# Layer stage: spectral products between those of attention and GCN, second norm in the next turn, norms in halves

## What was changed

In the layer stage the lists are put in another order. TensorE: vg, g, y, m, o, w, a, u, b, c, d. VectorE: the addition of u to x, the second norm's statistics and its scale move from pair t-1 to pair t-2, that is into the next turn, behind the work on vg; the first norm's statistics stand apart from the addition of o, behind the work on w. ScalarE: g ahead of y, and each norm is applied per lane, with m's or d's step between the halves. The additions get semaphores of their own (`oadd`, `uadd`), and the products that overwrite those PSUM buffers wait for them and no longer for the statistics. In vg the wait for d's reading stands ahead of the second half (t = 1) alone. Some start-up semaphores are merged, in the eigenvector stage as well (`steps_kept` goes into `found`). No product, copy or reduction is added or dropped.

```diff
--- before.py
+++ after.py
@@ -749,7 +749,7 @@
...
@@ -1381,12 +1381,12 @@
     x, big = T["x"], T["big"]
 
     names = ["vg", "va", "y", "yk", "o", "var1", "sd1", "scale1", "h1", "g", "gk", "m", "mk", "w", "wk", "u", "var2", "sd2", "scale2", "h2",
-             "a", "ak", "b", "bk", "c", "ck", "d", "dk"]
+             "a", "ak", "b", "bk", "c", "ck", "d", "dk", "oadd", "uadd"]
     S = {n: sem(f"p5_{n}") for n in names}
-    step = sem("p5_step"); hot_ready = sem("p5_hot"); upper = sem("p5_upper"); cut = sem("p5_cut"); x_kept = sem("p5_x_kept")
+    step = sem("p5_step"); upper = sem("p5_upper"); cut = sem("p5_cut"); x_kept = sem("p5_x_kept")
 
     DTr = sb("DTr", [P, E], F32R)
-    biasr = sb("biasr", [BR, P], F32R); sumr = sb("sumr", [BR, CH], F32R); bias_step = sem("p5_bias")
+    biasr = sb("biasr", [BR, P], F32R); sumr = sb("sumr", [BR, CH], F32R); ready = sem("p5_ready")
     V = [[sb(f"V{part}{l}", [P, CH], F32R) for part in ("hi", "lo")] for l in range(PAIR)]
 
     outer, middle = B[:PAIR], B[PAIR:]
@@ -1398,13 +1398,15 @@
         def _(v):
             link = Link(v, step)
 
-            def residual(k, done, banks, n):
+            def residual(k, done, banks):
 
                 for l in range(PAIR):
                     v.wait_ge(S[done], mark(k, l))
                     xs = x[:, bass.ds(of_pair(k, l), CH)]
-                    link.mark(nc.vector.tensor_tensor(xs, xs, banks[l][:, 1, :], ALU.add))
-                link.sync()
+                    nc.vector.tensor_tensor(xs, xs, banks[l][:, 1, :], ALU.add).then_inc(S[done + "add"], 1)
+
+            def statistics(k, done, n):
+                v.wait_ge(S[done + "add"], mark(k, PAIR - 1))
                 v.sem_inc(T["passed_v"], 1)
                 norm_statistics(nc, link, N[n], x, k).then_inc(S[f"var{n + 1}"], 1)
 
@@ -1430,30 +1432,33 @@
                                                            wt.rearrange("p (g d) -> p g d", d=1).broadcast_to([P, GB * HEADS, DH]), ALU.mult)
                         last.then_inc(S["va"], 1)
                 if name == "o":
-                    residual(k, "o", outer, 0)
+                    residual(k, "o", outer)
+                if name == "o statistics":
+                    statistics(k, "o", 0)
                 if name == "scale1":
                     scale(k, 0)
                 if name == "w":
                     biased(k, "w", "wk", middle, m3, T["L2_b2r"])
                 if name == "u":
-                    residual(k, "u", middle, 1)
+                    residual(k, "u", middle)
+                    statistics(k, "u", 1)
                 if name == "scale2":
                     scale(k, 1)
                 if name == "c":
                     biased(k, "c", "ck", outer, a3, T["L3_bg1r"])
 
-            nc.vector.tensor_copy(DTr[:, :], T["DT"][:, :]).then_inc(hot_ready, 1)
-
-            nc.vector.tensor_copy(biasr[:, :], T["L3_bg0"][:, :]).then_inc(bias_step, 1)
-            nc.vector.memset(sumr[:, :].bitcast(F32), 0.0).then_inc(bias_step, 1)
-            v.wait_ge(bias_step, 2)
+            nc.vector.tensor_copy(DTr[:, :], T["DT"][:, :]).then_inc(ready, 1)
+
+            nc.vector.tensor_copy(biasr[:, :], T["L3_bg0"][:, :]).then_inc(ready, 1)
+            nc.vector.memset(sumr[:, :].bitcast(F32), 0.0).then_inc(ready, 1)
+            v.wait_ge(ready, 3)
             for row in (0, 32, 64):
-                nc.vector.tensor_copy(sumr[row:row + 1, :], T["adjsum"][row:row + 1, :]).then_inc(bias_step, 1)
-            v.wait_ge(bias_step, 5)
-            nc.vector.tensor_tensor(biasr[32:33, :], T["L3_bg0"][32:33, :], biasr[32:33, :].bitcast(F32), ALU.subtract).then_inc(hot_ready, 1)
-            nc.vector.tensor_tensor(sumr[64:65, :], T["adjsum"][64:65, :], sumr[64:65, :].bitcast(F32), ALU.subtract).then_inc(hot_ready, 1)
-            piped(v, 3, [(0, "vg"), (0, "o"), (0, "scale1"), (1, "w"), (1, "u"), (1, "scale2"), (2, "c")], run, link,
-                  2 * (PAIR + NORM_STATISTICS + NORM_SCALE))
+                nc.vector.tensor_copy(sumr[row:row + 1, :], T["adjsum"][row:row + 1, :]).then_inc(ready, 1)
+            v.wait_ge(ready, 6)
+            nc.vector.tensor_tensor(biasr[32:33, :], T["L3_bg0"][32:33, :], biasr[32:33, :].bitcast(F32), ALU.subtract).then_inc(ready, 1)
+            nc.vector.tensor_tensor(sumr[64:65, :], T["adjsum"][64:65, :], sumr[64:65, :].bitcast(F32), ALU.subtract).then_inc(ready, 1)
+            piped(v, 3, [(0, "vg"), (2, "u"), (2, "scale2"), (0, "o"), (1, "w"), (0, "o statistics"), (0, "scale1"), (2, "c")], run, link,
+                  2 * (NORM_STATISTICS + NORM_SCALE))
 
         @block.gpsimd
         def _(pool):
@@ -1473,8 +1478,8 @@
 
         @block.scalar
         def _(a):
-            def keep(k, done, kept, banks, bank, dst, func=ACT.Copy, bias=0.0):
-                for l in range(PAIR):
+            def keep(k, done, kept, banks, bank, dst, func=ACT.Copy, bias=0.0, lanes=range(PAIR)):
+                for l in lanes:
                     a.wait_ge(S[done], mark(k, l))
                     nc.scalar.activation(dst(l), banks[l][:, bank, :], func, bias=bias).then_inc(S[kept], 1)
 
@@ -1482,29 +1487,27 @@
                 a.wait_ge(S[f"var{n + 1}"], k + 1)
                 nc.scalar.activation(N[n]["sd"][:, :], N[n]["q"][:, :], ACT.Sqrt).then_inc(S[f"sd{n + 1}"], 1)
 
-            def norm(k, n, h):
+            def norm(k, n, h, l):
                 a.wait_ge(S[f"scale{n + 1}"], k + 1)
                 a.sem_inc(T["passed_a"], 1)
-                for l in range(PAIR):
-                    normalise(nc, N[n], x, h, k, l).then_inc(S[f"h{n + 1}"], 1)
+                normalise(nc, N[n], x, h, k, l).then_inc(S[f"h{n + 1}"], 1)
 
             def run(k, name):
                 if name == "y":
                     keep(k, "y", "yk", outer, 0, lambda l: a1[l][:, :])
                 if name == "root1":
                     root(k, 0)
-                if name == "h1":
-
-                    norm(k, 0, h1)
+                for l in range(PAIR):
+                    if name == f"h1 {l}":
+                        norm(k, 0, h1, l)
+                    if name == f"h2 {l}":
+                        norm(k, 1, h2, l)
+                    if name == f"m {l}":
+                        keep(k, "m", "mk", middle, 1, lambda j: m2[j][:, :], ACT.Relu, T["L2_b1"][:, :], (l,))
                 if name == "g":
                     keep(k, "g", "gk", middle, 0, lambda l: m1[l][:, :])
-                if name == "m":
-                    keep(k, "m", "mk", middle, 1, lambda l: m2[l][:, :], ACT.Relu, T["L2_b1"][:, :])
                 if name == "root2":
                     root(k, 1)
-                if name == "h2":
-
-                    norm(k, 1, h2)
                 if name == "a":
                     keep(k, "a", "ak", outer, 0, lambda l: a1[l][:, :])
                 if name == "b":
@@ -1517,7 +1520,8 @@
                         nc.scalar.activation(states[:, l * GB:(l + 1) * GB, :], outer[l][:, 1, :].rearrange("p (b t) -> p b t", b=GB),
                                              ACT.Relu).then_inc(S["dk"], 1)
 
-            piped(a, 3, [(0, "y"), (1, "g"), (1, "m"), (0, "root1"), (0, "h1"), (2, "a"), (1, "root2"), (2, "b"), (2, "d"), (1, "h2")], run)
+            piped(a, 3, [(1, "g"), (0, "y"), (2, "root2"), (1, "m 0"), (2, "h2 0"), (1, "m 1"), (2, "h2 1"), (2, "a"), (0, "root1"), (2, "b"),
+                         (0, "h1 0"), (2, "d"), (0, "h1 1")], run)
 
         @block.tensor
         def _(p):
@@ -1538,11 +1542,11 @@
             def run(k, name):
                 if name == "vg":
                     for l in range(PAIR):
-                        if not (isinstance(k, int) and k < 3):
-
-                            p.wait_ge(S["dk"], mark(k - 3, l))
                         p.wait_ge(cut, mark(k, l))
                         for t in range(ET):
+                            if t and not (isinstance(k, int) and k < 3):
+
+                                p.wait_ge(S["dk"], mark(k - 3, l))
                             for part in range(2):
                                 last = nc.tensor.matmul(outer[l][:, t, :], DTr[:, t * P:(t + 1) * P], V[l][part][:, :], start=(part == 0), stop=(part == 1))
                         last.then_inc(S["vg"], 1)
@@ -1560,7 +1564,8 @@
                     flip(k, "h1", "g", middle, 0, h1, T["U"][:, :])
                 if name == "m":
 
-                    p.wait_ge(S["var2"], k)
+                    if not (isinstance(k, int) and k == 0):
+                        p.wait_ge(S["uadd"], mark(k - 1, PAIR - 1))
                     product(k, "gk", "m", middle, 1, m1, T["L2_W1"][:, :])
                 if name == "w":
                     flip(k, "mk", "w", middle, 0, m2, T["L2_W2"][:, :])
@@ -1580,10 +1585,10 @@
                     flip(k, "ck", "d", outer, 1, a3, T["adjT"][:, :])
                 if name == "o read":
 
-                    p.wait_ge(S["var1"], k + 1)
-
-            p.wait_ge(hot_ready, 3)
```

(13 more changed lines are left out.)

## What the kernel has to compute

```python
h = jnp.maximum(_layernorm(x, axis=-1), 0.0)
x = x + _L0_gnn_ref(h, adj, ...)             # two-layer net over the normalised adjacency, batch norms
h = jnp.maximum(_layernorm(x, axis=-1), 0.0)
x = x + _L1_gnn_ref(h, ...)                  # graph attention over 256 edges: weighted sum of values, then W_out
h = jnp.maximum(_layernorm(x, axis=-1), 0.0)
x = x + _L2_gnn_ref(h, adj, ...)             # spectral: U (relu(U^T h W1 + b1) W2 + b2), U from eigh
h = jnp.maximum(_layernorm(x, axis=-1), 0.0)
x = x + _L3_gnn_ref(h, adj, ...)             # relu(adj (h Wg0 + bg0)), relu(adj (. Wg1 + bg1)), then four LSTMs
```

## Baseline

| | whole span | 1137 to 1570 us (layer stage) | 1240 to 1480 us (full turns) |
|---|---|---|---|
| length, us | 2228.3 | 433.0 | 240.0 |
| PE (TensorE matmul) busy, us | 1840.0 | 384.3 | 218.8 |
| DVE (VectorE) busy, us | 1672.2 | 241.6 | 141.6 |
| ACT (ScalarE) busy, us | 1210.9 | 232.3 | 135.4 |
| POOL (GpSimd) busy, us | 116.9 | 55.3 | 33.4 |
| granted TensorE clock | 0.827 | 0.97 | 1.00 |

### One profiled run, no edit

The page is one execution under the profiler, slowest core; times in us unless marked ns, Lnnn a source line. Parts: engine busy times, 40 slices in busy tenths (PEclk is TensorE's granted clock), DMA queues, the critical chain, the costliest instruction groups (busy, mean ns, idle before and its releaser), DMA issues. The chain is left out here.

```text
span 2228.3 us, 35322 instructions
## 1 busy us (share of the span) xinstructions
PE 1840.0 (83%) x9135; PEld 1430.8 (64%) x9135; DVE 1672.2 (75%) x6963; ACT 1210.9 (54%) x2947; POOL 116.9 (5%) x335
## 2 busy tenths in 40 slices
PE   3688898898767764999558999998698999999898
PEld 3566666676523322555346777776488888888888
DVE  5899999999898887777565555564577777777776
ACT  1255555555356652666425555555466666666665
POOL 0001101111000000000020111110000000000000
PEclk7555555555589996999879999999799999999998
DMA  4200000000000000000000000000201101100100
GB/s 115 58 1 0 0 0 0 0 0 0 1 1 1 1 1 1 3 2 2 11 1 29 19 19 19 19 19 29 76 1 38 38 1 39 38 20 20 38 20 20
DMA packets 29401, 38.97 MB, mean 17 GB/s; under 512 B 2749, under 2 KB 21886, under 8 KB 28030
## 3 DMA queue, kind: packets, MB, share of 16 engines
q1 hardware_dynamic: 29310, 37.88, 5.2%
HBM read 20.57 MB, written 17.30 MB: 17 GB/s over the span
## 5 line engine op out<-in xcount | busy, mean ns | idle before, releaser
L1728 ACT ACTIVATE ls_g<-ls_gates,ls_lbias 128x256 f32<-128x256 f32 (+2 forms) x624 | 304.7, 564 | 111.7 <-PE ls_gates L1690 57.4
L1657 PE MATMUL ls_gates<-ls_Xhi,ls_Wih_hi 128*128 128x256 f32 (+2 forms) x624 | 215.5, 357 | 65.1 <-DVE ls_Xhi L1827 45.9
L1657 PE MATMUL ls_gates<-ls_Xhi,ls_Wih_lo 128*128 128x256 f32 (+2 forms) x624 | 212.0, 352 | 0.0
L1657 PEld LDWEIGHTS ls_gates<-ls_Xhi,ls_Wih_hi 128*128 128x128 f32 x624 | 128.3, 206 | 78.8 <-DVE ls_Xhi L1827 50.3
L642 ACT ACTIVATE eig_mu<-eig_pS,tiny 128x1 f32<-128x1 f32 x126 | 33.0, 262 | 243.2 <-PE eig_pS L709 239.1
L1657 PE MATMUL ls_gates<-ls_Xlo,ls_Wih_hi 128*128 128x256 f32 (+2 forms) x624 | 143.2, 348 | 0.2
L1479 ACT ACTIVATE g_lane<-g_B 128x512 f32<-128x512 f32 x128 | 74.5, 594 | 119.4 <-PE g_B L1554 67.1
L716 PE MATMUL eig_pP<-IAQ,eig_u 128*128 128x128 f32 x252 | 94.4, 475 | 48.6 <-DVE eig_u L493 46.9
L1657 PEld LDWEIGHTS ls_gates<-ls_Xhi,ls_Wih_lo 128*128 128x128 f32 x624 | 128.1, 205 | 8.7
L1774 ACT ACTIVATE ls_g<-ls_c 128x512 f32<-128x512 f32 (+2 forms) x144 | 70.4, 489 | 115.3 <-DVEq L1813 115.3
L716 PEld LDWEIGHTS eig_pP<-IAQ,eig_u 128*128 128x128 f32 x252 | 59.2, 292 | 104.7 <-DVE eig_u L493 104.7
(11 more groups left out here) (482 smaller groups left out, 4982.0 us busy)
## 6 DMA issues: line engine op xcount, KB each, us to landing
rest<-x SPq DMA_DIRECT2D x16, 512.0 KB, 2.6
ls_xr<-rest SPq DMA_DIRECT2D x8, 1024.0 KB, 4.8
out<-ls_xr SPq DMA_DIRECT2D x16, 512.0 KB, 3.2
raw_Wih<-in_Wih SPq DMA_DIRECT2D x1, 1024.0 KB, 4.9
raw_Whh<-in_Whh SPq DMA_DIRECT2D x1, 1024.0 KB, 6.9
scratch<-g_lane SPq DMA_DIRECT2D x32, 16.0 KB
g_lane<-scratch SPq DMA_DIRECT2D x1, 512.0 KB, 3.7
L_W<-in_L_W SPq DMA_DIRECT2D x2, 128.0 KB
```

The lines of the kernel that those rows point to most:

```text
L1657: return nc.tensor.matmul(G[l][:, q, 0:n].rearrange("p (w b) -> p w b", b=LB), Wx[w][:, w0 + q * P:w0 + (q + 1) * P], view(X(i, l, part), ...
L1728: return nc.scalar.activation(g[l][GATE[q]][:, 0:n], G[l][:, GATE[q], 0:n], ACT.Tanh if q == "g" else ACT.Sigmoid, bias=bias[:, (skip - 1) ...
```

## A guess before measuring

TensorE was taken to bound full turns: 14 turns, each 1.8 us shorter, save 25 us; partial turns return 8, leaving 17 us saved. Predicted 2210.5 us, range 2200 to 2221.

## On the chip

The changed kernel takes 2188.76 us (median of four runs, 2187.85 to 2190.45) beside 2226.97 us for the kernel before in the same runs.

The account below looks back on a forecast made before the run.

Parts of the forecast that it names:

- What bounds the stage: Full turns of the layer stage: TensorE bounds, busy 218.75 of 240 us; ScalarE and VectorE busy some 14.5 and 15.1 a turn.
- The gaps and their causes: TensorE's idle in a full turn: 0.53 us at vg (d's reading), 0.51 at y (VectorE's weighting), 0.83 at u (norm's scale).
- The floor of a turn: Full turn: TensorE works about 23.4 us, plus 0.5 idle left, so about 23.9 us, 1.8 shorter than 25.68.
- The partial turns: First and last turns: norms hidden before come into the open, about 3 us early and 5 at the end, returning 8 us.
- the exposed second norm: Last turn: second norm begins with only a, b, c, d behind it, about 5 us exposed.
- The way to the other side: ScalarE's m second lane and d behind norm halves: VectorE's norms 1.5 us late cut saving to 4 us, about 2231; slower 0.04.

## Looking back

### Why the prediction was right in kind and less than half the size

**The main cause.** In a turn of the layer stage's software pipeline TensorE makes eleven products: vg, y, o of attention, g, m, w, u of the spectral layer, a, b, c, d of GCN. The kernel went from 2226.97 to 2188.76 us because a full turn of the layer stage went from 25.68 to 22.67 us, and the thirteen turns from 3 to 15 carry 38.05 of the 39.34 us that the stage lost. With all other engines' work and all waits left out, TensorE's products of a turn took 21.76 us, so 3.92 us of the turn before was waiting, and the change took 3.0 of it. Two thirds of that came without the new order of the products: with TensorE's order of before and ScalarE's list fitted to it, but the later norms and the split wait in vg kept, the kernel took 2198.56 us with a turn of 23.68. By the starts of the products, 1.4 of these 2.0 us are the norms' new places (0.9 at u, 0.5 at c) and 0.5 the split wait in vg. The new order gave the last 1.0 us a turn. It needs the second norm out of c's way: with that norm back in its own turn, ahead of c on VectorE, and the new order kept, the kernel took 2258.33 us, slower than before, because VectorE's c stood behind that norm and d waited 3.47 us.

**What bounds the stage: right.** It was said that TensorE bounds a full turn and that ScalarE and VectorE can follow a shorter one. Both were busy 14.6 and 14.9 us of the 22.67, and TensorE's idle time fell to 1.04 us in a window of 240.

**The gaps and their causes: right.** Three were named, at vg (waiting for d's reading), at y (for VectorE's weighting) and at u (VectorE held by a norm). Two were shown by putting them back. With the wait for d's reading put back ahead of vg, 0.47 us of idle time came back there and the kernel took 2197.39 us. With TensorE's old order, ScalarE's list fitted to it and the norms in their new places, 0.49 us came back at y, while none came back at u. So the gap at y belonged to the order of the products, and the gap at u did not; that it went with the first norm's statistics, now behind w on VectorE, is read from the rows (u waited for VectorE's work on w) and was not undone alone. A fourth gap, 0.35 us at c, the forecast did not name; it went too.

**The floor of a turn: the step that failed.** The forecast took TensorE's busy time of a turn, 23.4 us, as work that stays, and added 0.5 us of idle time that it left standing: 23.9 us, a gain of 1.8 us a turn. The turn came to 22.67. Busy time on TensorE was not work here. The same products counted as 23.46 us busy in the kernel before, 22.57 in the changed kernel and 21.76 with every wait and all other engines' work taken away, all at a granted clock of 1.00. A matmul whose modelled end lies behind the start of the next one hides the wait between them. In the kernel before, w's weight load waited 0.75 us for ScalarE's copy of m, and w's matmuls had no idle time in front of them; from start to start that wait cost 0.16 us. Most of what was hidden stood at the visible gaps themselves: the four gaps with 2.22 us of idle time cost 3.28 us beside the products alone. The weight loads were the steadier row: 18.50, 18.57 and 18.46 us a turn, nearly the same in all three, so their share of the turn (72%, 82%, 85%) follows the turn's length. How much room there was they show only beside the 85% of the products alone, which no row of the kernel before holds. The thirteen turns gained 2.93 us each and not 1.8. The forecast counted fourteen, but turn 2, the first with all three pipeline stages, still waits for norms that the partial turns ahead of it leave in the open. Together the full turns gave 38 us and not 25, the larger part of what the forecast was short.

The Trainium skill warns of this in "Perfetto Trace Analysis", section "Identifying the Most-Contended Engine": the share of time in which TensorE's matmuls are busy is no good measure of its distance to the limit, and the share of the weight loads is a better one. The shares above agree: matmuls were busy for 91% of the turn before and for 99.6% of the turn after, which still held 0.9 us of waiting. The reason that the Trainium skill gives there, that pipelined instructions look smaller in the trace, is not what this trace shows: the busy time was larger than the work, 23.46 us beside 21.76. The Trainium skill's page "TensorE: Matmul & The Clock Gate", section "Step-by-step: what each phase is for", says that the next product's weights are loaded while the running matmul still streams. The trace agrees from both sides: in the changed kernel w's weights began to load at 1322.39 us, while o's matmuls ran to 1322.67 by their modelled end, and in the kernel before the late operand of w delayed that load, and with it the product.

**The partial turns: the second step that failed.** The first and last turns, in which not all three pipeline stages work, were to pay back 8 us, on the reading that the norms had been hidden there before. They had not. The kernel before waited 3.55 us for the first norm's statistics ahead of its second vg, and 6.44 us ahead of the third y, where VectorE had the second norm in front of the weighting. The changed kernel waits 0.78, 6.00 and 5.25 us at the start, the same sum (12.0 us beside 12.3 with the two short waits at u, 0.79 each, and two of 0.25 and 0.46 behind them). So the 2.1 us that the start gained are for the most part not in the waits; the granted clock from 1133 to 1200 us was 0.85 after and 0.82 before. At the end the exposed second norm, forecast at 5 us, did appear: 6.38 us of idle time ahead of the last a, where the kernel before had 2.68. In all, the idle time of the last two turns grew from 6.0 to 9.8 us, yet they took only 0.8 us longer. The clock made up for most of the rest: the kernel before ran 5.72 us of its last turn at a granted clock of 0.50 and 3.01 us of the turn ahead of it at 0.59, the changed kernel 3.49 us at 0.51. By an estimate from these rows that lost 4.1 us before and 1.7 after. The forecast had no term for it, so this part of the gain was luck. So the partial turns gained 1.3 us where 8 were to be lost, and that is the rest of the shortfall. The forecast rested on rows of full turns alone; the rows of the first and last turns of the kernel before show that the norms stood in the open there already.

**The way to the other side: a real mechanism, not met.** It was said that products behind ScalarE's halves of the norms would wait if VectorE's norms came late. In the changed kernel w's second lane waits 0.29 us for this, which costs 0.38 from start to start. That it can cost everything was seen with TensorE's old order and ScalarE's root still behind g: the root came 3.13 us late, w waited 1.58 us, and at 2227.32 us the kernel had lost its gain. The halves of the first norm matter: with each norm applied whole the kernel took 2205.23 us, and g's two lanes waited 0.64 and 0.38 us for the applied first norm. Those of the second norm did not help: in the same run w no longer waited, and a, which needs that norm, did not wait either.

What the parts add up to is not settled to the last microsecond, since they lean on each other: the run with ScalarE's list fitted changed two lists at once. Of the 0.9 us of waiting that a turn still holds, 0.38 stand in w, 0.32 in vg, whose second halves wait for d's reading, and 0.15 in d.

### What to carry to other kernels

Do not take TensorE's busy time as the floor of a stage when late operands break up its products. Run the products alone once, and compare the starts of the products, one by one, with the kernel's; the weight loads' share of the turn tells how much room is left only when its limit, 85% here, is known. When several engines have fixed lists, a reordering has to be made in all of them together: here the new order of the products with the second norm in its own turn lost 28 us against the kernel before, the rest of the change without that order won 30, and all together won 38. Before pricing what a longer pipeline exposes in its first and last turns, read what the old one already exposed there.

### What the runs showed of the hardware

A wait of some microseconds on TensorE cost more than itself in most places, but not in all. After 6.38 us of idle time in the last turn of the changed kernel, a took 3.65 us, where the same product takes 1.95 in a full turn; the granted clock was 0.51 in that stretch, the 1.2 GHz level, and 1.00 again in the next 4 us.

```profile
1518.48:1521.97 3.49, 3.49 (x16) 3.49 (x17) 0.00 (x0) 2.08 (x5) 0.00 (x0) 0.51 0.00 0
1522.00:1526.00 4.00, 4.00 (x24) 2.93 (x22) 0.69 (x1) 1.79 (x3) 0.00 (x0) 1.00 0.00 0
```

With the second norm back in its own turn, d waited 3.47 us in turn after turn. In ten turns running it then took 3.44 to 3.47 us; in the turn just ahead of these, after the same wait, 2.05. From d to the next vg that is 3.22 us at a granted clock of 0.54 and 1.81 at 1.00:

```profile
1285.35:1287.16 1.81, 1.81 (x17) 1.81 (x17) 0.54 (x1) 0.45 (x1) 0.00 (x0) 1.00 0.05 18
1311.31:1314.53 3.22, 3.22 (x16) 3.22 (x17) 0.54 (x1) 0.95 (x1) 0.00 (x0) 0.54 0.03 10
```

So a wait of 3.47 us cost 1.4 us more than it shows in ten turns, and nothing more in one; two turns earlier still, with d at 2.47 and 2.61 us, lie between. In the kernel before, shorter waits of the last two turns, 3.10 and 2.68 us, were followed by the lower clock too:

```profile
1538.77:1541.78 3.01, 3.01 (x4) 1.18 (x5) 0.00 (x0) 1.02 (x2) 0.00 (x0) 0.59 0.00 0
1557.04:1562.76 5.72, 5.72 (x20) 4.59 (x21) 0.00 (x0) 2.69 (x6) 0.00 (x0) 0.50 0.00 0
```
